# Scatter of expert rows in a mixture-of-experts stage: running sums gathered and rewritten, or added by the transfer

### What does this kernel compute?

```python
x = x + gnn(layernorm(x), src, dst, W1, b1, W2, b2)
xn = layernorm(x)                                   # (1250, 512)
top_vals, top_idx = top_k(xn @ wg, 2)               # 16 experts
dense_w = sum(one_hot(top_idx, 16) * softmax(top_vals)[..., None], axis=-2)
out = 0
for e in range(16):
    h = silu(xn @ w0[e]) * (xn @ w1[e])             # (1250, 1024)
    out = out + dense_w[:, e:e+1] * (h @ wo[e])
return x + out
```

### What was edited?

The gather of running sums and its buffer are gone. VectorE multiplies the product by the share and writes `rows_out`, and the scatter transfer carries an add, so that it adds its rows to those in `out`. The order of the transfers on `out` stays: the index list of the next block is copied only after both scatters of the block before have landed, and VectorE waits for that copy.

```diff
-            def fetch_sums(b):
-                g.tensor_copy(idx_sum[:, :], idx_all[:, bass.ds(b, 1), :].rearrange("p o c -> p (o c)")).then_inc(sum_idx, 1)
-                pool.wait_ge(sum_idx, b + 1)
+            def aim(b):
+                g.tensor_copy(idx_put[:, :], idx_all[:, bass.ds(b, 1), 2:4].rearrange("p o c -> p (o c)")).then_inc(put_idx, 1)
+                pool.wait_ge(put_idx, b + 1)
                 hold(1)
-                g.indirect_dma_start(out=part_sum[:, 0, :], **rows_at(out, idx_sum, 0)).then_inc(sum_got, 16)
-                g.indirect_dma_start(out=part_sum[0:SB, 1, :], **rows_at(out, idx_sum, 1)).then_inc(sum_got, 16)
-
-            def put_sums(b):
+
+            def add_rows(b):
                 for a, n in ((0, P), (1, SB)):
                     pool.wait_ge(yb_done, b * 2 + 3 + a)
                     hold(2 + a)
-                    g.indirect_dma_start(out=out, out_offset=bass.IndirectOffsetOnAxis(ap=idx_sum[0:n, 2 + a:3 + a], axis=0),
-                                         in_=new_sum[0:n, a, :], in_offset=None, bounds_check=N - 1, oob_is_err=False).then_inc(sum_put, 16)
+                    g.indirect_dma_start(out=out, out_offset=bass.IndirectOffsetOnAxis(ap=idx_put[0:n, a:a + 1], axis=0),
+                                         in_=rows_out[0:n, a, :], in_offset=None, bounds_check=N - 1, oob_is_err=False,
+                                         compute_op=ALU.add).then_inc(rows_put, 16)
...
             with pool.Fori(0, last_block) as b:
                 take_share(b + 1)
                 fetch(b + 2)
-                put_sums(b)
+                add_rows(b)
                 use_share(b + 1)
-                pool.wait_ge(sum_put, b * 32 + 32)
-                fetch_sums(b + 1)
-            put_sums(last_block)
+                pool.wait_ge(rows_put, b * 32 + 32)
+                aim(b + 1)
+            add_rows(last_block)
...
                 v.wait_ge(share_ready, b + 1)
-                v.wait_ge(sum_got, b * 32 + 32)
+                v.wait_ge(put_idx, b + 1)
                 for a, n in ((0, P), (1, SB)):
-                    V.scalar_tensor_tensor(new_sum[0:n, a, :], ps[0:n, 6 + a, :], share[0:n, a:a + 1], part_sum[0:n, a, :],
-                                           ALU.mult, ALU.add).then_inc(yb_done, 1)
+                    V.tensor_scalar(rows_out[0:n, a, :], ps[0:n, 6 + a, :], share[0:n, a:a + 1], None, ALU.mult).then_inc(yb_done, 1)
```

More of the change, by code:

```diff
@@ L183, in gnn_moe_kernel @@
         grow = at("grow", 95744, [P, 2, D + X])
-        part_sum = at("part_sum", 51200, [P, 2, D])
-        new_sum = at("new_sum", 55296, [P, 2, D])
+        rows_out = at("rows_out", 55296, [P, 2, D])
         z_b = at("z_b", 192512, [P, 2, HQ, ZC], BF16)
@@ L236, in gnn_moe_kernel @@
         idx_now = sb("idx_now", [P, 2], I32)
-        idx_sum = sb("idx_sum", [P, 4], I32)
+        idx_put = sb("idx_put", [P, 2], I32)
         share = sb("share", [P, 2])
@@ L316, in gnn_moe_kernel @@
         yb_done = sem("yb_done")
-        sum_idx, share_taken, share_ready = sem("sum_idx"), sem("share_taken"), sem("share_ready")
-        sum_got, sum_put = sem("sum_got"), sem("sum_put")
+        put_idx, share_taken, share_ready = sem("put_idx"), sem("share_taken"), sem("share_ready")
+        rows_put = sem("rows_put")
         HM = M // 2
@@ L545, in _ @@
             pool.wait_ge(slots_ready, 2)
-            fetch_sums(0)
+            aim(0)
             pool.wait_ge(blocks_ready, 1)
@@ L738, in _ @@
             expert(last_block, True)
-            act.wait_ge(sum_put, last_block * 32 + 32)
+            act.wait_ge(rows_put, last_block * 32 + 32)
             s.activation(table_load[:, 0:1], dinv[:, 0:1], ACT.Copy)
```

### Where does the old version spend its time?

How to read it: one execution, slowest core, us unless ns; L and a number is a source line. 1 busy time by engine, 2 the same in 40 slices (tenths; PEclk the granted TensorE clock), 3 DMA queues, 4 the chain that set the end, 5 groups by cost and what they waited for, 6 DMA issues and landing times.

```text
span 909.8 us, 16937 instructions
## 1 busy us (share of the span) xinstructions
PE 832.0 (91%) x6316; PEld 685.2 (75%) x6333; DVE 621.2 (68%) x912; ACT 409.9 (45%) x579; POOL 270.7 (30%) x306
## 2 busy tenths in 40 slices
PE   1999989999999999985597979999999999999994
PEld 0667877777777777874496868888898888988892
DVE  6995466556666575878896876777866777666840
ACT  1733223334443353132285765555655557455630
POOL 4020010000000001330547857544545435253421
PEclk9999999999999999995699989999999999999997
DMA  4000200111110104433599878889777787778410
GB/s 136 1 2 6 88 1 1 46 46 46 46 46 0 46 0 158 150 122 99 190 383 385 280 232 280 272 271 300 250 264 248 267 287 249 248 258 291 135 37 20
DMA packets 74064, 140.74 MB, mean 155 GB/s; under 512 B 8330, under 2 KB 12758, under 8 KB 74036
## 3 DMA queue, kind: packets, MB, share of 16 engines
q1 hardware_dynamic: 66980, 119.85, 39.0%
q0 software_dynamic: 7056, 20.51, 6.6%
HBM read 130.03 MB, written 12.54 MB: 157 GB/s over the span
## 4 chain that ended last, share of the span: by engine, by line
PE 73%; DVE 10%; issue 7%; POOL 4%; DMA 3%; ACT 1%; POOLq 0%; SPq 0%; DVEq 0%; ACTq 0%
PE ps L1470 10%; PE ps L1356 7%; PE ps L1345 7%; PE ps L1475 6%; PE ps L1477 6%; PE ps L1257 5%; PE ps L1402 5%; PE ps L1492 4%; PE ps L1493 4%; PE ps L1496 4%; PE ps L1342 4%; PE ps L1359 3%; DMA out<-new_sum,idx_sum 2%; DVE slots L797 2%; PE ps L1387 1%
## 5 line engine op out<-in xcount | busy, mean ns | idle before, releaser
L1040 DVE TENSOR_TENSOR w_l<-raw,w_r 128x2048 bf16<-128x2048 f32 x96 | 217.9, 2284 | 0.7 <-ACT w_r L668 0.5
L668 ACT ACTIVATE w_r<-raw 128x2048 fp32r<-128x2048 f32 x96 | 181.3, 1907 | 0.5 <-DMA raw<-in_L_ffn_wo 0.4
L1470 PE MATMUL ps<-xT_r,w_r 128*128 128x224 f32 x1024 | 150.1, 290 | 15.2 <-DVE h_f L1163 10.8
L1475 PE MATMUL ps<-xT_l,w_r 128*128 128x0 bf16 x1024 | 157.4, 233 | 0.0
L1477 PE MATMUL ps<-xT_r,w_l 128*128 128x0 bf16 x1024 | 156.1, 234 | 0.0
L1470 PEld LDWEIGHTS ps<-xT_r,w_r 128*128 128x128 f32 x1024 | 129.0, 196 | 13.6 <-DVE h_f L1163 11.2
L1492 PE MATMUL ps<-w_r,hT_r 128*128 128x512 f32 x232 | 101.4, 437 | 0.2 <-DVE hT_l L1169 0.2
L1475 PEld LDWEIGHTS ps<-xT_l,w_r 128*128 128x128 bf16 x1024 | 97.6, 98 | 3.2
L706 ACT ACTIVATE sil<-ps 128x448 f32<-128x448 f32 x64 | 34.8, 544 | 143.4 <-PE ps L1477 143.4
L1477 PEld LDWEIGHTS ps<-xT_r,w_l 128*128 128x128 bf16 x1024 | 98.4, 98 | 0.1
L467 POOL TENSOR_TENSOR pow_out<-pow_in,minus_half 128x9 f32<-128x9 f32 (+1 forms) x11 | 18.7, 1698 | 264.6 <-DVE pow_in L1020 261.4
(11 more groups left out here) (261 smaller groups left out, 1527.5 us busy)
## 6 DMA issues: line engine op xcount, KB each, us to landing
raw<-in_L_ffn_w SPq DMA_DIRECT2D x64, 1024.0 KB, 7.1
raw<-in_L_ffn_wo SPq DMA_DIRECT2D x32, 1024.0 KB, 6.1
raw<-in_L_gnn_W SPq DMA_DIRECT2D x16, 512.0 KB, 3.7
x_in<-in_x SPq DMA_DIRECT2D x1, 2304.0 KB
x_re<-in_x SPq DMA_DIRECT2D x9, 256.0 KB, 2.9
xn_rows<-xn SPq DMA_DIRECT2D x9, 256.0 KB, 2.1
out<-xt SPq DMA_DIRECT2D x9, 256.0 KB
grow<-xn_rows,idx_now POOLq DMA_INDIRECT x34, 6.6
```

Source lines behind the costliest of these rows:

```text
L668: s.activation(w_r[:, m, half, :], raw[piece][:, :], ACT.Copy).then_inc(rounded[piece], 1)
L1040: V.tensor_tensor(w_l[:, m, half, :], raw[piece][:, :], w_r[:, m, half, :].bitcast(F32), ALU.subtract).then_inc(rested[piece], 1)
L1470: T.matmul(into(j), w_r[:, mat, half, lo:lo + P], xT_r[:, k, :], start=j == 0 and k == 0, stop=False)
L1475: T.matmul(into(j).shape_from_register(wide), w_top[:, mat, half, 2 * lo + 1:2 * (lo + P):2], xT_l[:, k, :].shape_from_register(wide), sta ...
```

### How fast was the old version?

| | |
|---|---|
| median of 3 runs | 904.36 us (904.23 to 906.01) |
| profiled execution, own time | 911.61 us |
| profiled execution, span | 909.8 us |
| PE / DVE / ACT / POOL busy | 91% / 68% / 45% / 30% of the span |

### What was expected?

TensorE was taken to set the pace, except at about 480 to 530 us, where scatter, landing, index copy, gather and new_sum bind. 904.4 - 10.8 + 1 + 1.5 = 896.1, with a little given back 896.5 us, range 892.5 to 902.

### Faster or slower?

New time over old: 0.996, so close to no change.

The changed kernel takes 902.85 us (median of 20 runs, 900.11 to 904.55) against 906.21 us for the kernel before, run beside it (20 runs, 903.2 to 910.85). The ratio is 0.996, with a 95% interval of 0.9946 to 0.9973: faster by 2.4 to 4.9 us. I had forecast 896.5 us, from 904.36 us for the kernel before.

What follows compares the result with a forecast made beforehand.

Steps and rivals of the forecast that it cites:

- VectorE's wait goes to about nothing: Start of the expert loop, 480 to 530 us: VectorE's 15.8 us wait for gathered sums falls to about nothing.
- TensorE's 10.8 us of waiting come back almost whole: Same stretch: TensorE's 10.8 us standing still for h_f from VectorE is regained almost whole, the forecast's main gain.
- The adding scatter lands 2 to 3 us later under load: Two early blocks: scatter 2 to 3 us slower under weight load, VectorE waits that long in each; costs 1 us or so.
- The last scatter costs 1.5 us more at the end: Kernel end: last adding scatter, alone, takes 1 to 1.5 us more, its whole excess exposed; counted as 1.5 us.
- A little is given back to weights that are not yet split: TensorE, coming earlier, meets weights not yet split; a little is lost, moving the sum from 896.1 to 896.5 us.
- The way to the other side: Early blocks: adding scatter over three times the plain, about 26 us under load; TensorE waits, kernel about 915 us; slower 0.08.

### Why was the prediction wrong?

The direction was right, the size was not: 896.5 us forecast with a range up to 902.0, 902.85 us measured, and a gain of 2.4 to 4.9 us by the ratio where 7.9 us had been forecast (904.4 - 896.5). Of the 6.35 us between forecast and measured time 1.85 us are not the change's: the kernel before took 906.21 us beside it and not the 904.36 us on which the forecast stood. The rest, 4.5 us, is gain that did not come.

The main cause of the outcome: in the third and fourth block of the expert loop GpSimd's single row of work set the pace of TensorE, before and after. Before, it did so through the running sums: VectorE stood still 15.8 us for them, and TensorE 10.8 us for VectorE. After, it does so through the token rows of the next block, which GpSimd gathers only after it has waited for the scatter before: TensorE stands still 5.3 us for them, and works behind that at a granted clock of 0.50 until about 515 us. The fourth block got back all that its old wait and the low clock behind it had cost, 7.96 us. In the third block the new wait and its clock cost more than the old ones had, 1.15 us. Together the two blocks took 6.8 us less (54.84 instead of 61.65 us), and the end of the kernel, where the adding scatter lands later, gave 2.1 us back. With the token rows gathered ahead of GpSimd's wait for the scatter the kernel took 898.15 us, 0.9879 of the kernel before instead of 0.996, and the two blocks 49.89 us.

Step by step:

- VectorE's wait goes to about nothing, with the copy of the index list as its only condition. Right: 0.2 us.
- TensorE's 10.8 us of waiting come back almost whole. This is the step that failed. The 10.8 us were two waits, of 6.07 us in the third block and 4.73 us in the fourth. The second came back with more than its length, as the low clock behind it went too: the fourth block took 7.96 us less. The first did not come back: the third block took 1.15 us more. I followed the one wait that was there and did not ask what TensorE would need next, 7.5 us earlier than before. The token rows were hidden behind the wait: in the kernel before GpSimd issued their second gather at 496.14 us, and TensorE used them from 509.72 us on. In the changed kernel TensorE wanted them at 502.2 us (505.46 - 3.25), and GpSimd issued the second gather at 500.51 us, with 8.08 us to land. It had become later through the change itself: beside a VectorE that works the same two gathers took 3.99 and 2.86 us instead of 1.00 and 0.92, and the index copy ahead of them 2.66 us instead of 0.19.
- The adding scatter lands 2 to 3 us later under load, which costs 1 us or so. Too high: it landed after 9.12 us instead of 8.31 (8.37 us with the add taken off alone), the one a block later after some 6.0 us (508.06 us to the index copy at 514.08) instead of 8.00, VectorE waited 0.2 us, and the eleven blocks from the start of the fifth to that of the sixteenth took 314.72 us with the plain and with the adding scatter.
- The last scatter costs 1.5 us more at the end. A little low: the stretch from the last block's start to the end took 42.22 us instead of 40.16, 2.1 us more. The landing took 4.40 instead of 2.74 us and the issue 1.60 instead of 1.02 us. With the add taken off alone it took 39.95 us.
- A little is given back to weights that are not yet split. This was the wrong place: from 470 to 545 us TensorE waited for no split weights (its one wait for VectorE, 0.4 us, was for the rest of the hidden values, `hT_l`) and 5.3 us for token rows.
- The way to the other side, an adding scatter over three times as slow and a kernel of about 915 us. It did not come: 9.12 is 1.1 times 8.31.

Removing VectorE's wait alone, with the adding scatter in place, gained nothing in the times. With the gather of sums kept but read by nobody the kernel took 908.86 us, 1.0006 of the kernel before (0.9989 to 1.0024): VectorE waited 0.2 us and TensorE 9.9 us for token rows. The two blocks still took 4.0 us less than before, and 3.1 us of that went back at the end and in the first two blocks. So what made the change a gain in the times is that it takes the gather off GpSimd too, out of the way of the token gather.

The order of the transfers had to stay. The Trainium skill says in "DMA: Bandwidth & Descriptors", section "Rules for kernel authors", that an accumulating transfer reads its destination and writes it later, and that another write in between is lost, so the earlier one's semaphore is to be waited for. No run here shows such a loss, since every kernel that adds kept that wait; only its place was moved.

### What carries over to other kernels?

When a wait is removed, ask of the engine that gains what its next input is, who issues that, and when; if the same in-order engine issues both, the second input can be the next wait, as here. Put the transfers that TensorE needs next ahead of a wait that they do not depend on, and price GpSimd's instructions by rows where VectorE works, not by rows from its idle time. The adding transfer cost nothing here where its landing was hidden, and its full excess, 2.1 to 2.3 us, at the end of the kernel.

### What did the runs show of the hardware?

- The adding scatter against the plain one, at the end of the kernel: 4.40 against 2.74 us to land for the last transfer, of up to 96 rows of 2 KB, and 1.60 against 1.02 us on GpSimd for the transfer of 128 rows ahead of it; with the add taken off the changed kernel, 2.71 and 1.03 us. In the two other kernels that add, the last transfer landed after 4.61 and 4.75 us.
- GpSimd beside VectorE's 2.28 us TENSOR_TENSOR: an index copy of 128x2 took 2.66 us instead of 0.19, an indirect gather's issue 3.99 us instead of 1.00. These pairs come from the same lines of two kernels. Three index copies that ran beside it ended with it: 0.05 us after it in the kernel before (490.91 against 490.86 us), 0.04 us after it twice in the changed one (491.20 against 491.16 us and 495.53 against 495.49 us). No run held VectorE still on purpose, so contention is what the rows fit, and not isolated by an experiment.
- TensorE's granted clock was 0.50 after its waits of 6.07 us (before) and 3.25 us (after). Before, work began again at 500.75 us, and the clock was 0.96 from 504 to 508 us. After, it began again at 505.46 us, stopped once more for 2.06 us ahead of 508.64 us, and the clock was still 0.63 from 512 to 516 us. So these waits cost TensorE more than their length: MATMULs of the down product followed each other at 0.43 us at a clock of 0.50 and at 0.23 us at 1.00.
